# Second norm moved into the last stretch of the delta net, an order of steps for each unit, and attention by groups of four heads

## The chip, the cores and the metric

The kernel runs on one core of one Trainium2 chip. The metric is the device time of one execution in microseconds; the times are medians of several runs.

## The reference

Eight sequences of 512 tokens and 128 channels go through a layer norm, a gated delta net, a second layer norm, and a block of attention and experts. Cut to what matters:

```python
def reference(...):
    def _L0_attn_ref(...):                      # gated delta net: L=512, 12 heads, DK=64, DV=128
        q, k, v = (silu(causal_depthwise_conv(h @ W, conv)) for W, conv in ...)
        gk = -exp(A_log) * softplus(h @ Wgk + dt_bias)
        beta = sigmoid(h @ Wb + b_b)
        q, k = l2norm(q) * SCALE, l2norm(k)
        def step(S, (qt, kt, vt, bt, gt)):
            S = S * exp(gt)
            delta = (vt - einsum('bhk,bhkv->bhv', kt, S)) * bt
            S = S + einsum('bhk,bhv->bhkv', kt, delta)
            return S, einsum('bhk,bhkv->bhv', qt, S)
        o = o * rsqrt(mean(o * o) + 1e-5) * g_norm_weight * g * sigmoid(g)   # g = h @ Wg
        return o @ Wo
    def _L0_ffn_ref(X, ...):
        h = rmsnorm(X, norm1_w)
        attn = softmax((h @ wq) (h @ wk)^T * scale)   # 16 heads of 8, no mask
        X = X + (attn (h @ wv)) @ wo
        h2 = rmsnorm(X, norm2_w)
        ...                                     # top 2 of 8 experts and a shared one, SwiGLU
        return X + moe_out
    h = layernorm(x) * (1 + ca) + sa
    x = x + ga * _L0_attn_ref(h, ...)
    h = layernorm(x) * (1 + cb) + sb
    return x + gb * _L0_ffn_ref(h, ...)         # x: 8 x 512 x 128, float32
```

## The kernel before

Two sequences form a pair, and a hardware loop runs four pairs, one after the other, each through the same phases. The delta net of a pair is cut into four units (two halves of the time axis, six heads each); in every unit the projections, the short convolution, the key products and the triangular inverse come first, and a scan over four chunks of 64 tokens follows. Each engine has one instruction stream, put together from several generators that yield a mark before every step: the step with the lowest mark comes next, and the marks come from the table M, where all four entries of a row are alike. Each phase ends in a barrier of all engines, and the second norm is a phase of its own between the delta net and attention: two layer-norm halves of 128x512 on VectorE, with the powers on GpSimd, the transposes on TensorE and the copy to h1T on ScalarE.

Attention works in four quarters (a sequence and eight of its 16 heads). For a quarter, TensorE computes scores whose row maxima VectorE takes (16 reductions of 128x1024), the negative maxima are written into three spare columns of the queries, the queries are transposed again ("again"), and TensorE computes the transposed scores, which ScalarE exponentiates straight into the probabilities that the value matmuls read. The maxima of one quarter run beside the exponentials of the quarter before it.

Of the kernel before, what the change touches and what calls it, by code (L numbers as in the profile page):

```python
# [13 lines left out]
ALU = mybir.AluOpType  # L14
# [7 lines left out]
CK = 64  # L22
# [278 lines left out]
def merged(*streams):  # L301
# [13 lines left out]
M = dict(  # L315
    z_mm=(-8.1469, -8.1469, -8.1469, -8.1469), stat_mm=(0.061, 0.061, 0.061, 0.061),
    conv_mm=(-0.119, -0.119, -0.119, -0.119), tok_mm=(1.7178, 1.7178, 1.7178, 1.7178),
    v_mm=(1.6953, 1.6953, 1.6953, 1.6953), seg_mm=(3.7968, 3.7968, 3.7968, 3.7968),
    seg_step=(0.211, 0.211, 0.211, 0.211), key0_mm=(4.0478, 4.0478, 4.0478, 4.0478),
    key1_mm=(4.4441, 4.4441, 4.4441, 4.4441), key2_mm=(5.6874, 5.6874, 5.6874, 5.6874),  # L320
    kk0_mm=(5.0151, 5.0151, 5.0151, 5.0151), kk1_mm=(5.1514, 5.1514, 5.1514, 5.1514),
    sel_mm=(10.3134, 10.3134, 10.3134, 10.3134), x1_mm=(14.7828, 14.7828, 14.7828, 14.7828),
    y10_mm=(15.1142, 15.1142, 15.1142, 15.1142), y11_mm=(14.9736, 14.9736, 14.9736, 14.9736),
    x20_mm=(15.3112, 15.3112, 15.3112, 15.3112), x21_mm=(15.3656, 15.3656, 15.3656, 15.3656),
    y20_mm=(15.9932, 15.9932, 15.9932, 15.9932), y21_mm=(16.0727, 16.0727, 16.0727, 16.0727),
    turn0_mm=(2.8814, 2.8814, 2.8814, 2.8814), turn1_mm=(2.9166, 2.9166, 2.9166, 2.9166),
    out_mm=(3.3322, 3.3322, 3.3322, 3.3322), gate_mm=(-0.7209, -0.7209, -0.7209, -0.7209),
    state_mm=(-0.1367, -0.1367, -0.1367, -0.1367), solve_mm=(0.3521, 0.3521, 0.3521, 0.3521),
    update_mm=(0.7651, 0.7651, 0.7651, 0.7651), z_act=(-8.0908, -8.0908, -8.0908, -8.0908),
    stat_act=(-7.3906, -7.3906, -7.3906, -7.3906), conv_init=(0.328, 0.328, 0.328, 0.328),  # L330
    conv_silu=(1.032, 1.032, 1.032, 1.032), tok_out=(1.8925, 1.8925, 1.8925, 1.8925),
    v_out=(1.7244, 1.7244, 1.7244, 1.7244), squares=(-0.3688, -0.3688, -0.3688, -0.3688),
    seg_exp=(4.0987, 4.0987, 4.0987, 4.0987), key0_out=(4.423, 4.423, 4.423, 4.423),
    key1_out=(4.8643, 4.8643, 4.8643, 4.8643), key2_out=(5.8065, 5.8065, 5.8065, 5.8065),
    sel_out=(10.3181, 10.3181, 10.3181, 10.3181), x1_out=(14.4095, 14.4095, 14.4095, 14.4095),
    diagonal=(15.7327, 15.7327, 15.7327, 15.7327), x20_out=(15.7084, 15.7084, 15.7084, 15.7084),
    x21_out=(10.3951, 10.3951, 10.3951, 10.3951), y20_out=(16.2809, 16.2809, 16.2809, 16.2809),
    y21_out=(16.4635, 16.4635, 16.4635, 16.4635), gate_silu=(-0.4838, -0.4838, -0.4838, -0.4838),
    u_out=(0.5487, 0.5487, 0.5487, 0.5487), o_out=(1.1068, 1.1068, 1.1068, 1.1068),
    turn0_out=(3.2267, 3.2267, 3.2267, 3.2267), turn1_out=(-3.4163, -3.4163, -3.4163, -3.4163),  # L340
    z_vec=(0.0266, 0.0266, 0.0266, 0.0266), l_vec=(-3.5105, -3.5105, -3.5105, -3.5105),
    stat_vec=(-0.9815, -0.9815, -0.9815, -0.9815), taps=(0.716, 0.716, 0.716, 0.716),
    norms=(3.4652, 3.4652, 3.4652, 3.4652), normalise=(3.9649, 3.9649, 3.9649, 3.9649),
    kk0_out=(5.6922, 5.6922, 5.6922, 5.6922), kk1_out=(-2.1323, -2.1323, -2.1323, -2.1323),
    flip=(13.2709, 13.2709, 13.2709, 13.2709), y1_out=(15.4458, 15.4458, 15.4458, 15.4458),
    residual=(-0.2006, -0.2006, -0.2006, -0.2006), new_state=(1.5618, 1.5618, 1.5618, 1.5618),
    variance=(2.4085, 2.4085, 2.4085, 2.4085), gated=(-1.1568, -1.1568, -1.1568, -1.1568),
    projected=(3.7756, 3.7756, 3.7756, 3.7756), fixtures=(-0.2654, -0.2654, -0.2654, -0.2654),
    seg_in=(3.2893, 3.2893, 3.2893, 3.2893), decays=(4.5455, 4.5455, 4.5455, 4.5455),
    decay_step=(-12.5397, -12.5397, -12.5397, -12.5397), key_pow=(3.3572, 3.3572, 3.3572, 3.3572),  # L350
    key_ends=(4.8319, 4.8319, 4.8319, 4.8319), unit=(7.6011, 7.6011, 7.6011, 7.6011),
    substitute=(10.2318, 10.2318, 10.2318, 10.2318), sub_step=(0.1892, 0.1892, 0.1892, 0.1892),
    expand=(5.0185, 5.0185, 5.0185, 5.0185), o_square=(1.8805, 1.8805, 1.8805, 1.8805),
    o_norm=(1.9833, 1.9833, 1.9833, 1.9833), tail=(0, 0, 0, 0.8189))
# [5 lines left out]
def delta_net(nc, t):  # L360
# [13 lines left out]
    wide = p.sb("kq_tokens", [128, 2048])  # L374
# [14 lines left out]
    tk = wide[:, 0:2048].rearrange("p (n w c h d) -> p n w c h d", n=2, w=2, c=HALF, h=2)  # L389
# [7 lines left out]
    x2 = inv[:, 0:768].rearrange("p (g i) -> p g i", g=SU)  # L397

# [20 lines left out]
        "var_done", "rstd_done", "og_done", "on_ready", "oT_ps", "oT_done", "y_ps", "y_done", "scan_chain"))  # L419

# [26 lines left out]

    ring = []
# [12 lines left out]
    for g in range(CHUNKS):  # L461
        ring += [(after(g) + M[f"turn{j}_mm"][g // HALF], "turn", g, j) for j in range(2)]
        ring += [(after(g) + M["out_mm"][g // HALF], "out", g, 0)]
    latest = {}
# [9 lines left out]
    def emptied(eng, kind, u, n):  # L474
# [11 lines left out]
        elif kind == "key":  # L486
            eng.wait_ge(key_done, 9 * u + n + 1)
        elif kind == "kk":
            eng.wait_ge(kk_used, 6 * u + n + 1)
        elif kind == "sel":  # L490
            eng.wait_ge(a16_ok, u + 1)
        elif kind == "x1":
            eng.wait_ge(x1_ok, u + 1)
        elif kind == "y1":
            eng.wait_ge(y1_ok, 3 * u + (1 if n == 0 else 3))
        elif kind == "x2":
            eng.wait_ge(x2_ok, 2 * u + n + 1)
        elif kind == "turn":
            eng.wait_ge(oT_done, 2 * u + n + 1)
        elif kind == "out":  # L500
            eng.wait_ge(y_done, u + 1)
        else:
            eng.wait_ge(y2_ok, 4 * u + 2 * (n + 1))
# [14 lines left out]
    with nc.Block() as block:  # L518
        @block.tensor
        def _(pe):  # L520
# [130 lines left out]
            def local():  # L651
                for mark, kind, u, n in ring:
# [19 lines left out]
                    elif kind == "out":  # L672
                        projected(u)
                    else:
# [99 lines left out]

            def scan():
# [17 lines left out]
        def _(a):  # L793
# [46 lines left out]
            def transposed():  # L840
                for u in range(UNITS4):
                    for b in range(12):
                        yield P * u + b + M["tok_out" if b < 6 else "v_out"][u]
                        if b < 6:
# [6 lines left out]
                            a.activation(tk[:, k % 2, w, :, :, :].rearrange("p c h d -> p (c h d)"), bank("tok", u, b)[:, :],  # L851
                                         ACT.Copy).then_inc(tok_done, 1)
                            if w:
                                yield P * u + b + M["squares"][u]
                                a.wait_ge(tok_done, 6 * u + b + 1)
                                if k:
                                    a.wait_ge(key_ps, 3 * k - 1)
                                a.activation(sq[:, :, :].rearrange("p x d -> p (x d)"),
                                             tk[:, k % 2, :, :, :, :].rearrange("p w c h d -> p (w c h d)"),
# [105 lines left out]
            merged(gates(), convolutions(), activations(), transposed(), decays(), channels(), inverses(), scan(), outputs())  # L965

        @block.vector
        def _(ve):
# [76 lines left out]
            def normalise(u, n):  # L1045
# [9 lines left out]
                ve.tensor_tensor(kn[:, :, :, :], tk[:, k % 2, 0, :, :, :], bc(Q[:, 0, :, :].unsqueeze(3), *sh),  # L1055
                                 ALU.mult).then_inc(kn_done, 1)
                ve.tensor_tensor(qn[:, :, :, :], tk[:, k % 2, 1, :, :, :], bc(Co[:, 1, :, :].unsqueeze(3), *sh),
# [113 lines left out]
            merged(gates(), convolutions(), keys(), products(), inverses(), scan(), outputs())  # L1171

        @block.gpsimd
        def _(g_):
# [29 lines left out]
            def keys_values():  # L1204
                for u in range(UNITS4):
                    for n in range(3):
# [9 lines left out]
                        g_.tensor_tensor(qg[:, :, :, :], tk[:, k % 2, 1, :, :, :], bc(co[:, k % 2, 2, :, :].unsqueeze(3), *sh),  # L1216
                                         ALU.mult).then_inc(qg_done, 1)
                        if u >= 2 and n == 0:
                            g_.wait_ge(su_ps, su_count(HALF * (u - 1) - 1))
                        g_.tensor_tensor(kd[u % 2][:, :, n * 128:(n + 1) * 128].rearrange("p c (h d) -> p c h d", h=2),  # L1220
                                         tk[:, k % 2, 0, :, :, :], bc(co[:, k % 2, 0, :, :].unsqueeze(3), *sh),
# [53 lines left out]
            merged(fixtures(), decays(), keys_values(), inverses(), scan())  # L1275
    p.close()


def second_norm(nc, t):

    p = Phase(nc)
    sq, st = p.sb("sq_b", [128, TILES, HID]), p.sb("st_b", [128, 3, TILES])
    hn = p.sb("h_rms", [128, TILES, HID])
    half = lambda b: slice(b * HALF, (b + 1) * HALF)
    ps = p.ps("ps_b1", [128, 2, 512])
    vch, pow_in, pow_out, hn_ok, hT_ps, hT_ok, blank = (p.sem(n) for n in (
        "vch_b", "pow_in_b", "pow_out_b", "hn_ok", "h1T_ps", "h1T_ok", "slots_blank"))
    with nc.Block() as block:
        @block.gpsimd
        def _(g):  # L1290
            def raised(k):
                z = st[:, 1 + k // 2, half(k % 2)]
                g.wait_ge(pow_in, k + 1)
                g.tensor_tensor(z, z, t.mhalf[:, 0:HALF], ALU.pow).then_inc(pow_out, 1)

            def blanked(slots, s):
                e = slots[:, s, :, :].rearrange("p g (k d) -> p g k d", d=AD)
                g.memset(e[:, :, 5:8:2, :], 0.0).then_inc(blank, 1)

            blanked(t.kx, 0)  # L1300
            blanked(t.kx, 1)
            blanked(t.qs, 0)
            raised(0)
            blanked(t.qs, 1)
            g.wait_ge(blank, 2)
            for s in range(2):
                g.memset(t.kx[:, s, :, MAX_AT:MAX_AT + 3], 1.0).then_inc(blank, 1)
            raised(1)
# [753 lines left out]
```

## Time and profile before

| | |
|---|---|
| median of 3 runs | 3168.78 us (3160.31 to 3172.44) |
| the profiled execution: time, span | 3167.97 us, 3166.4 us |
| PE matmul busy | 2410.3 us (76%) |
| DVE busy | 1799.3 us (57%) |
| ACT busy | 1427.8 us (45%) |
| POOL busy | 1055.0 us (33%) |
| granted TensorE clock, mean | 0.854 |

The span is the profiled execution from its first to its last instruction. PE is TensorE, PEld its weight loads, DVE is VectorE, ACT is ScalarE, POOL is GpSimd; a busy time counts overlapping instructions once. In the first pair the delta net ends at about 532 us, the second norm at about 550 us and attention at about 687 us; the second norm of the last pair starts 2344.2 us after that of the first (its first instruction at 532.7 us and at 2876.9 us), so a pair takes about 781 us.

### The profile page before, as it was taken

How to read it: one execution, taken by the hardware profiler on the slowest of the kernel's cores; microseconds unless marked ns; L12 is line 12 of the kernel's file. 1: busy time of each engine (PE TensorE's matmuls, PEld its weight loads, DVE VectorE, ACT ScalarE, POOL GpSimd, SP SyncE). 2: the span in 40 equal slices, each digit the busy share in tenths (PEclk: the TensorE clock that was granted, in tenths of full speed). 3: DMA queues.
4: the chain of work that ended last, by engine and by line, in shares of the span. 5: the costliest groups of instructions: out<-in, count | busy, mean ns of one | idle time of the engine just before them, and what ended most of it. 6: DMA issues, size and time to landing. Idle time of an engine off the chain costs nothing. (4 is left out here: it accounts for less than half of the span.)

```text
span 3166.4 us, 75740 instructions
## 1 busy us (share of the span) xinstructions
PE 2410.3 (76%) x31971; PEld 1561.5 (49%) x32011; DVE 1799.3 (57%) x3700; ACT 1427.8 (45%) x2483; POOL 1055.0 (33%) x1397
## 2 busy tenths in 40 slices
PE   3688885779678887577967888758796788874878
PEld 1466664326446656422634666642363466663245
DVE  4566644745547564484554666357356557635735
ACT  3455531652444553265244455336424445533732
POOL 2464543100245454400034555440003446444000
PEclk9798877899878888788977898878797889887899
DMA  2000000010000000001000000000100000000010
GB/s 56 2 2 2 2 3 1 1 45 7 8 2 2 2 2 3 1 1 52 1 8 2 2 2 3 2 1 1 52 1 8 2 2 2 3 2 1 1 52 7
DMA packets 35724, 27.83 MB, mean 9 GB/s; under 512 B 5022, under 2 KB 34726, under 8 KB 35366
## 3 DMA queue, kind: packets, MB, share of 16 engines
q1 hardware_dynamic: 35366, 22.75, 2.7%
q8 instruction: 262, 4.29, 0.6%
q14 instruction: 96, 0.79, 0.1%
HBM read 20.65 MB, written 2.10 MB: 7 GB/s over the span
## 5 line engine op out<-in xcount | busy, mean ns | idle before, releaser
L1018 DVE SCALAR_TENSOR_TENSOR conv_acc<-conv_ps,taps,conv_acc 128x506 f32<-128x506 f32 (+2 forms) x576 | 428.5, 744 | 122.5 <-ACT conv_acc L820 111.1
L1624 DVE TENSOR_REDUCE row_max<-max_ps 128x2 f32<-128x1024 f32 x256 | 299.7, 1219 | 81.6 <-PE max_ps L1466 80.6
L1608 ACT ACTIVATE probs<-sT_ps 128x512 f32<-128x512 f32 x512 | 266.2, 612 | 68.9 <-PE sT_ps L1498 68.9
L545 PE MATMUL conv_ps<-hT,w_kqv 128*128 128x512 f32 x384 | 245.7, 726 | 2.3 <-issue 1.8
L1211 POOL TENSOR_TENSOR kq_ss<-kq_ss,minus_half 128x16 f32<-128x16 f32 x48 | 139.3, 2902 | 250.3 <-DVE kq_ss L1043 250.3
L1498 PE MATMUL sT_ps<-q_T,k_T 64*128 64x512 bf16 x512 | 171.2, 422 | 56.2 <-ACT probs L1608 43.6
L561 PE MATMUL work_ps<-ident,conv_out 128*128 128x128 f32 x768 | 132.4, 299 | 105.9 <-ACT conv_out L837 81.0
L1857 ACT ACTIVATE gate_silu<-gate_ps 128x512 f32<-128x512 f32 x144 | 85.6, 597 | 265.4 <-PE up_ps L1796 264.4
L837 ACT ACTIVATE conv_out<-conv_acc 128x512 f32<-128x512 f32 x192 | 120.3, 627 | 128.1 <-DVE conv_acc L1018 126.7
L561 PEld LDWEIGHTS work_ps<-ident,conv_out 128*128 128x128 f32 x768 | 91.7, 150 | 173.0 <-ACT conv_out L837 123.5
L1269 POOL TENSOR_TENSOR o_var<-o_var,minus_half 128x6 f32<-128x6 f32 x64 | 124.9, 1952 | 149.8 <-DVE o_var L1138 149.8
L939 ACT ACTIVATE gate<-us 128x384 f32<-128x384 f32 x128 | 58.9, 489 | 251.7 <-PE us L697 170.3
L1901 DVE TENSOR_TENSOR hidden<-up_ps,gate_silu 128x512 f32<-128x512 f32 x144 | 98.4, 690 | 128.0 <-ACT gate_silu L1857 127.6
L1712 POOL COPY x_ffn<-x 128x1024 f32<-128x1024 f32 x4 | 4.2, 1042 | 496.5 <-POOLq L58 496.5
L1127 DVE SCALAR_TENSOR_TENSOR state<-state,gam_all,us 128x128 f32<-128x128 f32 x336 | 91.7, 342 | 136.7 <-PE ks L753 136.7
L1512 PE MATMUL ctx_ps<-probs,v_and_one 128*32 128x512 f32 x1024 | 154.4, 678 | 9.3 <-ACT probs L1608 9.3
L1266 POOL TENSOR_TENSOR o_sq<-o_tile 128x768 f32<-128x768 f32 x64 | 93.9, 1468 | 200.9 <-ACT o_tile L952 126.6
L1794 PE MATMUL gate_ps<-h2T,gate_up_w 128*128 128x512 f32 x288 | 153.4, 615 | 3.0 <-DVE hidden L1901 3.0
L1805 PEld LDWEIGHTS down_ps<-down_w,hidden 128*128 128x128 f32 x1152 | 139.3, 192 | 32.5 <-issue 31.8
L772 PE MATMUL work_ps<-wo,o_T 128*128 128x128 f32 x768 | 133.9, 340 | 27.1 <-ACT o_T L962 20.0
L1796 PE MATMUL up_ps<-h2T,gate_up_w 128*128 128x512 f32 x288 | 150.0, 603 | 0.0
L1498 PEld LDWEIGHTS sT_ps<-q_T,k_T 64*128 64x128 bf16 x512 | 44.5, 96 | 203.5 <-ACT probs L1608 142.5
(341 smaller groups left out, 5476.1 us busy)
## 6 DMA issues: line engine op xcount, KB each, us to landing
gate_up_w<-in_L_ffn_e_gate SPq DMA_DIRECT2D x4, 1024.0 KB, 5.4
gate_up_w<-in_L_ffn_e_up SPq DMA_DIRECT2D x4, 1024.0 KB, 7.8
down_w<-in_L_ffn_e_down SPq DMA_DIRECT2D x8, 512.0 KB, 9.0
x<-in_L_attn_hidden_states SPq DMA_DIRECT2D x10, 256.0 KB, 4.1
out<-h_ffn SPq DMA_DIRECT2D x16, 128.0 KB, 2.5
w_kqv<-in_L_attn_Wv SPq DMA_DIRECT2D x1, 768.0 KB
wg<-in_L_attn_Wg SPq DMA_DIRECT2D x1, 768.0 KB
wo<-in_L_attn_Wo SPq DMA_DIRECT2D x1, 768.0 KB
```

The lines of the kernel that those rows point to most:

```text
L545: pe.matmul(conv(b), t.w[:, w * 128:(w + 1) * 128], t.hT[:, :, PAD + start:PAD + start + N], start=True, stop=True).then_inc(conv_ps, 1)
L561: m = pe.transpose(o[:, c * 128:(c + 1) * 128], sl[:, b % 2, c, :, :].rearrange("p s t -> p (s t)"), t.ident[:, :])
L772: m = pe.matmul(o[:, 0:HID], oT[:, h, :], t.wo[:, HU * ph + h, :], start=h == 0, stop=h == HU - 1)
L1018: ve.scalar_tensor_tensor(out=ac[:, b % 2, :, d:N], in0=conv(b)[:, :, 0:N - d], scalar=t.taps[:, w, j:j + 1], in1=ac[:, b % 2, :, d:N], op ...
L1211: g_.tensor_tensor(flat, flat, t.mhalf[:, 0:4 * HALF], ALU.pow).then_inc(rs_done, 1)
L1498: pe.matmul(sc[n % RING][:, :], t.kT[rows2[r], s, h2, keys * 128:(keys + 1) * 128], t.qT[rows2[r], s, h2, :], start=True, stop=True).then_ ...
L1512: last = pe.matmul(cx[32 * j:32 * j + 32, :], t.va[:, s, keys, 4 * g + j, :], pt[:, M % PR, j, :], start=keys == 0, stop=keys == TQ - 1)
L1608: a.activation(pt[:, M % PR, e, :], sc[n % RING][:, :], ACT.Exp).then_inc(exp_ok, 1)
L1624: v.tensor_reduce(mx[:, s, q, h:h + 2], mb[u % 2][:, :, :], AX, ALU.max).then_inc(max_ok, 1)
L1794: pe.matmul(gp[k % 3][:, :], t.wgu[:, e, 0, f * 128:(f + 1) * 128], t.h2T[:, b * 512:(b + 1) * 512], start=True, stop=True)
L1796: pe.matmul(up[k % 3][:, :], t.wgu[:, e, 1, f * 128:(f + 1) * 128], t.h2T[:, b * 512:(b + 1) * 512], start=True, stop=True).then_inc(gu_ps, 1)
L1805: m = pe.matmul(bank("down", n)[:, c * 128:(c + 1) * 128], hid[:, n % 2, f, c * 128:(c + 1) * 128], t.wdn[:, e, f, :], start=f == 0, stop= ...
```

## The change

The phase second_norm is gone. Its work stands in the delta net as a stream second() on each of four engines, in three parts (tiles 0 to 3, 4 to 6, and 7), each released by the scan's y_done of its last tile, with marks of its own (sec_a to sec_out), and with its transposes in the ring of the two working PSUM banks. Its scratch is the storage of the inverse, and the buffer of key and query tokens is replaced by the storage of h_ffn and h1T, which are allocated for the whole program. The blanking of the query and key slots, which GpSimd did in the second norm, is done at the start of attention, by VectorE; the ones beside the values stay with GpSimd. The table M has its own value for each unit (and for each quarter of the chunks). Attention goes by eight groups of four heads instead of four quarters of eight: 8 reductions before each return of the maxima into the queries, one "again" bank for each group, taken in a ring with the score banks, and a new order of scores, maxima and value matmuls on TensorE. The core of the diff:

```diff
@@ -313,45 +313,50 @@
 M = dict(
-    z_mm=(-8.1469, -8.1469, -8.1469, -8.1469), stat_mm=(0.061, 0.061, 0.061, 0.061),
-    conv_mm=(-0.119, -0.119, -0.119, -0.119), tok_mm=(1.7178, 1.7178, 1.7178, 1.7178),
-    v_mm=(1.6953, 1.6953, 1.6953, 1.6953), seg_mm=(3.7968, 3.7968, 3.7968, 3.7968),
...
+    z_mm=(-78.2879, -8.1469, -8.1469, -8.1469), stat_mm=(-0.1164, 0.061, 0.061, 0.061),
+    conv_mm=(0.6305, -0.2223, -0.256, -0.1183), tok_mm=(2.6143, 1.4398, 1.3496, 1.4441),
+    v_mm=(2.9695, 1.5872, 1.1781, 1.9293), seg_mm=(1.7143, 3.5346, 3.7431, 4.0493),
...
+    key1_mm=(-11.4924, -16.61, 4.4394, 4.1691), key2_mm=(6.3522, 4.8574, 5.4596, 5.4974),
...
+    kk0_mm=(5.6966, 4.6663, 5.171, 4.5648), kk1_mm=(-55.6389, -43.3412, -29.2412, -36.313),
...
+    turn0_mm=(2.9993, 2.8558, 2.2478, 0.2785), turn1_mm=(-46.4369, -26.0495, -26.0039, -53.4522),
...
+    state_mm=(-18.4427, -9.4242, -50.156, -97.5804), solve_mm=(0.6758, 0.2895, 0.233, 0.059),
...
+    u_out=(0.5629, 0.4875, 0.7051, 8.3768), o_out=(0.949, 1.5434, 1.7351, 10.3426),
...
+    sec_a=(-1.801, 2.7532, -13.2457, 0), sec_b=(-10.8285, -101.0813, -17.3942, 0),
+    sec_pow0=(17.4695, 50.5974, -18.1671, 0), sec_c=(-3.6967, -1.0457, -3.3841, 0),
+    sec_d=(-17.8632, -58.4714, -34.5457, 0), sec_pow1=(20.6445, -4.0329, 21.9466, 0),
+    sec_e=(5.3249, 10.5607, 2.7142, 0), sec_mm=(59.6655, 24.3565, -13.4919, 0),
+    sec_out=(21.5339, 56.7675, 13.7677, 0))
...
-    wide = p.sb("kq_tokens", [128, 2048])
-    tk = wide[:, 0:2048].rearrange("p (n w c h d) -> p n w c h d", n=2, w=2, c=HALF, h=2)
+    tk = [z[:, :, :].rearrange("p a b -> p (a b)").rearrange("p (w c h d) -> p w c h d", w=2, c=HALF, h=2) for z in (t.hf, t.h1T)]
...
+    nsq, hn = (inv[:, at:at + 1024].rearrange("p (c d) -> p c d", c=TILES) for at in (0, 1024))
+    nst = inv[:, 2048:2048 + 3 * TILES].rearrange("p (k c) -> p k c", k=3)
+    PARTS = [slice(0, HALF), slice(HALF, TILES - 1), slice(TILES - 1, TILES)]
...
+    def norm_at(u):
+        return after((CHUNKS - 3, CHUNKS - 2, CHUNKS - 1)[u]) + M["projected"][3]
...
+            def normed(u):
+                o = bank("nrm", u, 0)
+                pe.wait_ge(hn_ok, u + 1)
+                emptied(pe, "nrm", u, 0)
+                for k, c in enumerate(range(TILES)[PARTS[u]]):
+                    m = pe.transpose(o[:, k * 128:(k + 1) * 128], hn[:, c, :], t.ident[:, :])
+                m.then_inc(hT_ps, 1)
...
+            def second():
+                for u in range(len(PARTS)):
+                    yield norm_at(u) + M["sec_out"][u]
+                    a.wait_ge(hT_ps, u + 1)
+                    c0, c1 = PARTS[u].start, PARTS[u].stop
+                    a.activation(t.h1T[:, :, c0 * CK:c1 * CK].rearrange("p s (c t) -> p c s t", c=c1 - c0),
+                                 bank("nrm", u, 0)[:, 0:128 * (c1 - c0)].rearrange("p (c s t) -> p c s t", c=c1 - c0, s=2),
...
+            def second():
+                nlink = linker(ve, nch)
+                for u in range(len(PARTS)):
+                    cs = PARTS[u]
+                    nsh = [128, cs.stop - cs.start, HID]
+                    row = lambda m: bc(t.modbc[:, m * HID:(m + 1) * HID].unsqueeze(1), *nsh)
+                    x, h, z = t.x[:, cs, :], t.hf[:, cs, :], nsq[:, cs, :]
+                    mean, var, var2 = (nst[:, k, cs] for k in range(3))
+                    yield norm_at(u) + M["sec_a"][u]
+                    if u == 0:
+                        ve.wait_ge(sq_done, 3 * UNITS4)
+                        ve.wait_ge(kend_done, 3 * UNITS4)
+                        ve.wait_ge(qn_done, 3 * UNITS4)
+                        ve.wait_ge(y2_ps, 2 * UNITS4)
+                        ve.wait_ge(diag_act, 2 * UNITS4)
+                    ve.wait_ge(y_done, (2 * HALF, CHUNKS - 1, CHUNKS)[u])
+                    nlink(ve.tensor_reduce(mean, x, AX, ALU.add))
+                    nlink(ve.tensor_scalar(mean, mean, 1.0 / HID, None, ALU.mult))
+                    nlink(ve.tensor_tensor(h, x, bc(mean.unsqueeze(2), *nsh), ALU.subtract))
+                    yield norm_at(u) + M["sec_b"][u]
+                    nlink(ve.tensor_tensor(z, h, h, ALU.mult))
+                    nlink(ve.tensor_reduce(var, z, AX, ALU.add))
+                    ve.tensor_scalar(var, var, 1.0 / HID, 1e-5, ALU.mult, ALU.add).then_inc(pow_in, 1)
+                    yield norm_at(u) + M["sec_c"][u]
+                    ve.wait_ge(pow_out, 2 * u + 1)
+                    nlink(ve.tensor_tensor(h, h, bc(var.unsqueeze(2), *nsh), ALU.mult))
+                    nlink(ve.tensor_tensor(h, h, row(4), ALU.mult))
+                    nlink(ve.tensor_tensor(h, h, row(3), ALU.add))
+                    yield norm_at(u) + M["sec_d"][u]
+                    nlink(ve.tensor_tensor(z, h, h, ALU.mult))
+                    nlink(ve.tensor_reduce(var2, z, AX, ALU.add))
+                    ve.tensor_scalar(var2, var2, 1.0 / HID, 1e-6, ALU.mult, ALU.add).then_inc(pow_in, 1)
+                    yield norm_at(u) + M["sec_e"][u]
+                    ve.wait_ge(pow_out, 2 * u + 2)
+                    ve.tensor_tensor(hn[:, cs, :], h, bc(var2.unsqueeze(2), *nsh), ALU.mult).then_inc(hn_ok, 1)
+
+            merged(gates(), convolutions(), keys(), products(), inverses(), scan(), outputs(), second())
...
+            def second():
+                for u in range(len(PARTS)):
+                    for k in range(2):
+                        yield norm_at(u) + M[f"sec_pow{k}"][u]
+                        z = nst[:, 1 + k, PARTS[u]]
+                        g_.wait_ge(pow_in, 2 * u + k + 1)
+                        g_.tensor_tensor(z, z, t.mhalf[:, 0:PARTS[u].stop - PARTS[u].start], ALU.pow).then_inc(pow_out, 1)
...
-def second_norm(nc, t):
...
-    QUARTERS = [(s, hh) for s in range(2) for hh in range(2)]
-    PAIRS_Q = TQ * AH // 4
-    STEPS = 8
-    LAST = len(QUARTERS) * STEPS - 1
+    GROUPS = [(s, g) for s in range(2) for g in range(4)]
+    EACH = 2 * TQ
+    LAST = len(GROUPS) * TQ - 1
+    ring = []
+    for M in range(LAST + 1):
+        ring += [("again", M // TQ)] * (M % TQ == 0) + [("score", 4 * M + e) for e in range(4)]
+    place = {job: k for k, job in enumerate(ring)}
...
+            g.memset(t.va[:, :, :, :, AD:32], 1.0).then_inc(ones, 1)
...
             def again(i):
-                s, hh = QUARTERS[i]
+                s, g = GROUPS[i]
                 pe.wait_ge(neg_ok, i + 1)
-                if i:
-                    pe.wait_ge(exp_ok, 4 * STEPS * i)
-                else:
-                    pe.wait_ge(tr_ok, 3 * TQ)
-                    pe.wait_ge(x_ok, 4)
-                    pe.wait_ge(va_ok, 2)
-                for j in range(2):
-                    for q in range(TQ):
-                        for b in range(2):
-                            at = 8 * q + 4 * hh + 2 * j + b
-                            m = pe.transpose(again_bank(i, j)[:, 2 * q + b, :], blocks(s, 0)[:, at * 128:(at + 1) * 128],
-                                             t.identb[:, :])
-                    m.then_inc(again_ps, 1)
+                emptied(pe, "again", i)
+                for q in range(TQ):
+                    for b in range(2):
+                        at = 8 * q + 2 * g + b
+                        m = pe.transpose(as_blocks(score_bank("again", i))[:, 2 * q + b, :], blocks(s, 0)[:, at * 128:(at + 1) * 128], t.identb[:, :])
+                m.then_inc(again_ps, 1)
 
             def score(n):
                 M, e = divmod(n, 4)
                 if M > LAST:
...
-            for u in range(PAIRS_Q):
+            for u in range(EACH):
                 maxima(u)
-                if 2 <= u < 10:
-                    turned(2 * TQ + u - 2)
-            maxima(PAIRS_Q)
-            maxima(PAIRS_Q + 1)
+                turned(2 * TQ + u)
+            maxima(EACH)
+            maxima(EACH + 1)
             again(0)
-            maxima(PAIRS_Q + 2)
             for n in range(RING):
                 score(n)
-            maxima(PAIRS_Q + 3)
             for M in range(LAST + 1):
-                i, m = divmod(M, STEPS)
-                u = PAIRS_Q + 2 * M + 2
+                i, m = divmod(M, TQ)
+                u = EACH * (i + 1) + 2 + 2 * m
+                if not m:
+                    maxima(u)
                 score(4 * M + 3)
-                if m:
-                    maxima(u)
-                if m < STEPS - 1:
+                if m < TQ - 1:
                     score(4 * M + 4)
+                    maxima(u + 1)
                     score(4 * M + 5)
+                    maxima(u + 2)
                     score(4 * M + 6)
                     values(M)
-                    if m:
-                        maxima(u + 1)
                 else:
+                    maxima(u + 1)
+                    if i + 1 < len(GROUPS):
+                        again(i + 1)
                     values(M)
-                    maxima(u + 1)
-                    if i + 1 < len(QUARTERS):
-                        again(i + 1)
-                    maxima(u + 2)
                     for e in range(RING):
                         score(4 * M + 4 + e)
-                    maxima(u + 3)
 
...
+            for s in range(2):
+                for w in (1, 0):
+                    v.memset(eights(s, w)[:, :, 5:8:2, :], 0.0).then_inc(blank, 1)
+                    if w:
+                        v.wait_ge(blank, 3 * s + 1)
+                        v.memset(t.kx[:, s, :, MAX_AT:MAX_AT + 3], 1.0).then_inc(blank, 1)
...
-            for i in range(len(QUARTERS)):
-                for u in range(PAIRS_Q * i, PAIRS_Q * (i + 1)):
+            for i in range(len(GROUPS)):
+                for u in range(EACH * i, EACH * (i + 1)):
...
+        t.hf = sb("h_ffn", [128, TILES, HID])
+        t.h1T = sb("h1T", [128, 2, L])
...
-                t.hf = sb("h_ffn", [128, TILES, HID], c=a)
...
-                    second_norm(nc, t)
                     attention(nc, t)
```

## Rows read from the trace of the kernel before

**Rows 1.** Timeline of TensorE, first pair: start us, us, line, operation, count, [idle before].

```profile
528.01 2.93 PE L772 MATMUL work_ps<-wo,o_T 128*128 128x128 f32 x12 [0.58 <-ACT o_T L962]
547.25 1.11 PE L1346 MATMUL ps_b<-ident,h_rms 128*128 128x128 f32 x4 [16.31 <-DVE h_rms L1340]
...
551.73 4.71 PE L1519 MATMUL max_ps<-wqkv,h1T 128*128 128x128 f32 x24 [1.77 <-PEq L58]
```

**Rows 2.** Timeline of VectorE and ScalarE, around the first exponentials of the first pair.

```profile
569.15 18.19 DVE L1624 TENSOR_REDUCE row_max<-max_ps 128x2 f32<-128x1024 f32 x16 [0.53 <-PE max_ps L1466]
...
590.01 1.94 ACT L1583 ACTIVATE q_T<-sT_ps 128x1024 bf16<-128x1024 bf16 x2 [9.65 <-PE sT_ps L1483]
...
593.26 3.54 ACT L1608 ACTIVATE probs<-sT_ps 128x512 f32<-128x512 f32 x7
```

**Rows 3.** Windows: busy us (count) of PE, PEld, DVE, ACT, POOL; PE clock; DMA.

```profile
420.00:532.00 112.00, 83.91 (x1519) 70.66 (x1519) 39.69 (x99) 31.72 (x65) 44.54 (x51) 0.76 0.01 2
...
593.00:630.00 37.00, 30.76 (x195) 7.76 (x194) 26.05 (x27) 28.10 (x54) 0.00 (x0) 0.95 0.00 1
```

More of the change, by code:

```diff
@@ L322 @@
[L322 to L333, printed above, removed]
@@ L419, in delta_net @@
         "var_done", "rstd_done", "og_done", "on_ready", "oT_ps", "oT_done", "y_ps", "y_done", "scan_chain"))
+    nch, pow_in, pow_out, hn_ok, hT_ps, h1_ok = (p.sem(n) for n in (
+        "norm_chain", "norm_pow_in", "norm_pow_out", "hn_ok", "h1T_ps", "h1T_ok"))
     sh = [128, HALF, 2, DK]
@@ L463, in delta_net @@
         ring += [(after(g) + M["out_mm"][g // HALF], "out", g, 0)]
+    ring += [(norm_at(u) + M["sec_mm"][u], "nrm", u, 0) for u in range(len(PARTS))]
     latest = {}
@@ L501, in emptied @@
             eng.wait_ge(y_done, u + 1)
+        elif kind == "nrm":
+            eng.wait_ge(h1_ok, u + 1)
         else:
@@ L963, in outputs @@
                                      ACT.Copy).then_inc(oT_done, 1)
-            merged(gates(), convolutions(), activations(), transposed(), decays(), channels(), inverses(), scan(), outputs())
+            def second():
[5 more added lines that the diff above has]
+                                 bank("nrm", u, 0)[:, 0:128 * (c1 - c0)].rearrange("p (c s t) -> p c s t", c=c1 - c0, s=2),
+                                 ACT.Copy, scale=t.n1w[:, 0:1]).then_inc(h1_ok, 1)
+            merged(gates(), convolutions(), activations(), transposed(), decays(), channels(), inverses(), scan(), outputs(),
+                   second())
         @block.vector
@@ L1418, in turn_bank, with score_bank, emptied @@
         return tb[n % 4 if n < 2 * TQ else n % 2]
-    def again_bank(i, j):
-        return as_blocks(sc[(4 * STEPS * i + 1 + j) % RING])
+    def score_bank(kind, n):
+        return sc[place[kind, n] % RING]
+    def emptied(eng, kind, n):
+        k = place[kind, n]
+        if k >= RING:
+            kind, n = ring[k - RING]
+            eng.wait_ge(exp_ok if kind == "score" else again_ok, n + 1)
+        else:
+            eng.wait_ge(*((x_ok, 4), (va_ok, 2), (tr_ok, 3 * TQ))[k])
+    blank, ones = (p.sem(n) for n in ("slots_blank", "ones_ok"))
     with nc.Block() as block:
@@ L1436, in turned @@
                     s, w, q = 0, n % 2, n // 2
+                    if not q:
+                        pe.wait_ge(blank, 2 + w)
                     pe.wait_ge((q0_ok, slots_ok)[w], 1)
@@ L1444, in turned @@
                     pe.wait_ge(slots_ok, 2 + w)
+                    if not q:
+                        pe.wait_ge(blank, 4 + 2 * w)
                     if n == 2 * TQ + 1:
@@ L1490, in score @@
                     return
-                i, m = divmod(M, STEPS)
-                s, hh = QUARTERS[i]
-                h2, r, keys = 4 * hh + 2 * (m // TQ) + e // 2, e % 2, m % TQ
-                if m == 0 or m == TQ:
-                    pe.wait_ge(again_ok, 2 * i + 1 + (e >= 2 or m == TQ))
-                if n >= RING:
-                    pe.wait_ge(exp_ok, n - RING + 1)
-                pe.matmul(sc[n % RING][:, :], t.kT[rows2[r], s, h2, keys * 128:(keys + 1) * 128], t.qT[rows2[r], s, h2, :],
+                i, keys = divmod(M, TQ)
+                s, g = GROUPS[i]
+                h2, r = 2 * g + e // 2, e % 2
+                if not keys and not e:
+                    pe.wait_ge(again_ok, i + 1)
+                emptied(pe, "score", n)
+                pe.matmul(score_bank("score", n)[:, :], t.kT[rows2[r], s, h2, keys * 128:(keys + 1) * 128], t.qT[rows2[r], s, h2, :],
                           start=True, stop=True).then_inc(sc_ps, 1)
             def values(M):
-                i, m = divmod(M, STEPS)
-                s, hh = QUARTERS[i]
-                g, keys = 2 * hh + m // TQ, m % TQ
+                i, keys = divmod(M, TQ)
+                s, g = GROUPS[i]
                 pe.wait_ge(exp_ok, 4 * (M + 1))
@@ L1510, in values @@
                         pe.wait_ge(tr_ok, 3 * TQ)
+                        pe.wait_ge(ones, 1)
                 for j in range(4):
@@ L1578, in copied_again @@
             def copied_again(i):
[L1579 to L1584 removed]
+                s, g = GROUPS[i]
+                a.wait_ge(again_ps, i + 1)
+                a.activation(t.qT[:, s, 2 * g:2 * g + 2, :].rearrange("p b (q t) -> p q b t", q=TQ),
+                             as_blocks(score_bank("again", i)).rearrange("p (q b) t -> p q b t", q=TQ), ACT.Copy).then_inc(again_ok, 1)
             def context(G):
```

178 lines of the change are left out of this document (53 added, 125 removed).

## The prediction

> Three places change in each of the four pairs. The first is the seam between delta net and attention. TensorE finishes the last output projection near 530.9 us and starts attention's first matmul at 551.73 us, and in between it waits 16.31 us for the norm's VectorE chain [rows 1]. About half of that can go: tiles 0 to 6 can be normalised while the last chunks' serial chain leaves VectorE idle (39.69 us busy of 112 [rows 3]), and one barrier goes. What stays on the path is tile 7: some thirteen small VectorE steps, two powers, a transpose and a copy, estimated at 7 to 8 us since the wait of 16.31 us holds the same chain for two halves of four tiles, beside the crossing. Of 20.8 us some 10 go, 40 us over four pairs.
>
> The second is attention's start. ScalarE waits 9.65 us for the transposed queries, which wait for 16 reductions of 18.19 us in all [rows 2]. With eight the first exponential comes about 9 us earlier, and after the last maxima only 16 exponentials follow instead of 32. The gain is limited by the stretch behind it, where TensorE is busy 30.76 us of 37 and ScalarE 28.10 [rows 3], so not all of it lasts: 9 us a pair, 36 us. The blanking on VectorE falls into a wait and costs nothing.
>
> The third is the delta net's order, some 510 us of a pair. No row tells its sign; a granted clock of 0.76 and idle engines in its last stretch [rows 3] leave room, and I count 6 us a pair, 24 us, as the least certain term.
>
> Sum: 3168.8 - 40 - 36 - 24 = 3069 us; I give 3065.
>
> The strongest way to end slower: the new order puts steps that are not ready ahead of ready ones on the in-order engines and costs 25 us or more a pair, which outweighs both other gains, for about 3195 us. The range holds between a neutral or slightly harmful order and one that gives 20 us a pair.

## The result, and the profile after

The changed kernel takes 3049.62 us (median of 4 runs, 3046.78 to 3054.62), the kernel before 3170.61 us in the runs taken with it (3160.31 to 3181.7). The ratio is 0.962, with a 95% interval from 0.9584 to 0.9655: 121 us less.

The profiled execution of the change took 3054.62 us. The page of the change, its span and its busy times:

```profile
span 3053.0 us, 75788 instructions
...
PE 2377.0 (78%) x31979; PEld 1557.6 (51%) x32011; DVE 1836.9 (60%) x3872; ACT 1439.9 (47%) x2495; POOL 1047.2 (34%) x1381
```

The busy times differ from those before by 1 to 2% (TensorE 33 us less, VectorE 38 us more); what went is mainly time in which the engines waited. Starts of five instructions mark the stretches of a pair: the first convolution matmul, the last addition to x in the delta net, the first copy of attention's projections on ScalarE, the table load that ScalarE does just ahead of the first exponential (it stands for the start of the exponentials wherever the span of a pair's exponentials is given), and the first copy of the phase behind attention on GpSimd. Read from the traces and added over the four pairs (the fifth row over the three that have a next pair):

| stretch | before, us | after, us | difference |
|---|---|---|---|
| delta net: first convolution to last addition to x | 1906.6 | 1918.4 | +11.8 |
| seam: last addition to x to first copy of the projections | 90.0 | 41.6 | -48.4 |
| attention up to its exponentials | 153.3 | 114.3 | -39.0 |
| attention from there to the next phase | 428.1 | 391.3 | -36.8 |
| experts and the next pair's start | 408.2 | 407.3 | -0.9 |

Attention as a whole gives 75.8 us and the seam 48.4; the delta net takes 11.8 back. Together with the last row that is 113.3 of the 113.4 us between the two spans.

The seam of the second pair after, in the timeline of TensorE, answers to [rows 1]:

```profile
1276.94 2.93 PE L790 MATMUL work_ps<-wo,o_T 128*128 128x128 f32 x12 [0.58 <-ACT o_T L988]
1279.66 1.06 PE L798 MATMUL work_ps<-ident,inverse_work 128*128 128x128 f32 x4
1282.23 0.55 PE L798 MATMUL work_ps<-ident,inverse_work 128*128 128x128 f32 x3 [1.51 <-DVE inverse_work L1241]
1287.17 0.47 PE L798 MATMUL work_ps<-ident,inverse_work 128*128 128x128 f32 x1 [4.39 <-DVE inverse_work L1241]
1289.20 3.11 PE L1526 MATMUL max_ps<-wqkv,h1T 128*128 128x128 f32 x13 [1.56 <-PEq L58]
```

From the end of the last output projection (1279.87 us) to attention's first matmul there are now 9.3 us. What is left is the seven transposes of tiles 0 to 6 with a wait of 1.51 us, 4.39 us of waiting for tile 7's norm on VectorE, and the crossing of the phase. Part 1 (tiles 4 to 6) is not out of the way in time: in this pair its last steps hold VectorE until 1280.56 us, when the last output projection has been done for 0.7 us, and its closing product, with a wait of 0.44 us for GpSimd, stands between the last addition to x and tile 7's norm.

The start of attention after, timelines of VectorE and ScalarE in the first pair, answers to [rows 2]. The reductions stand in pieces of 3, 2 and 3 instead of one run of 16, and the wait for the transposed queries is 2.54 us instead of 9.65:

```profile
553.42 3.49 DVE L1624 TENSOR_REDUCE row_max<-max_ps 128x2 f32<-128x1024 f32 x3 [0.53 <-PE max_ps L1481]
557.29 2.36 DVE L1624 TENSOR_REDUCE row_max<-max_ps 128x2 f32<-128x1024 f32 x2 [0.38 <-PE max_ps L1481]
560.13 3.49 DVE L1624 TENSOR_REDUCE row_max<-max_ps 128x2 f32<-128x1024 f32 x3 [0.48 <-PE max_ps L1481]
...
566.12 1.02 ACT L1583 ACTIVATE q_T<-sT_ps 128x1024 bf16<-128x1024 bf16 x1 [2.54 <-PE sT_ps L1492]
...
568.45 3.66 ACT L1608 ACTIVATE probs<-sT_ps 128x512 f32<-128x512 f32 x7
```

The last stretch of the delta net and attention's exponentials in windows (columns as in [rows 3]; the last three rows are the first, the second and the last of the eight groups of the second pair):

```profile
1161.00:1281.00 120.00, 87.56 (x1753) 71.02 (x1751) 57.39 (x137) 37.08 (x76) 52.14 (x74) 0.80 0.01 2
...
1317.90:1329.70 11.80, 10.69 (x56) 2.20 (x56) 8.61 (x12) 9.10 (x17) 0.00 (x0) 0.71 0.01 1
1329.70:1341.60 11.90, 10.61 (x73) 2.64 (x72) 10.74 (x15) 9.82 (x19) 0.00 (x0) 1.00 0.00 1
...
1400.80:1412.60 11.80, 8.91 (x56) 2.21 (x56) 0.26 (x2) 9.74 (x19) 0.00 (x0) 1.00 0.01 2
```

From the second group to the last TensorE has the full granted clock (1.00), in all four pairs. In the kernel before, windows of an eighth of the second pair's exponentials show 0.87 behind a turn from one quarter to the next, and again in the last quarter:

```profile
1421.10:1433.90 12.80, 10.77 (x65) 2.94 (x65) 8.04 (x8) 9.78 (x18) 0.00 (x0) 0.87 0.00 0
1433.90:1446.70 12.80, 10.70 (x75) 2.65 (x75) 10.96 (x11) 9.56 (x19) 0.00 (x0) 1.00 0.01 1
1446.70:1459.50 12.80, 9.12 (x55) 2.37 (x47) 1.32 (x6) 8.64 (x16) 0.00 (x0) 0.87 0.00 0
```

### The profile page after: what moved, and what is told of

Its sections match the earlier page's. It is cut to its first block and busy times, and to the rows that moved or that the text cites. A ratio compares the mean times of both kernels' runs of the same rounds, so it can differ in the third digit from the quotient of the medians.

```text
span 3053.0 us, 75788 instructions
## 1 busy us (share of the span) xinstructions
PE 2377.0 (78%) x31979; PEld 1557.6 (51%) x32011; DVE 1836.9 (60%) x3872; ACT 1439.9 (47%) x2495; POOL 1047.2 (34%) x1381
## 5 line engine op out<-in xcount | busy, mean ns | idle before, releaser
L1624 DVE TENSOR_REDUCE row_max<-max_ps 128x2 f32<-128x1024 f32 x256 | 303.8, 1221 | 41.5 <-PE max_ps L1481 39.6
L561 PE MATMUL conv_ps<-hT,w_kqv 128*128 128x512 f32 x384 | 252.6, 745 | 9.4 <-DVE conv_acc L1054 5.2
L846 ACT ACTIVATE conv_acc<-conv_ps,taps 128x512 f32<-128x512 f32 x192 | 131.5, 685 | 156.6 <-PE conv_ps L561 155.9
L577 PE MATMUL work_ps<-ident,conv_out 128*128 128x128 f32 x768 | 141.9, 315 | 70.6 <-ACT conv_out L863 48.9
L1183 DVE TENSOR_TENSOR o_sq<-work_ps,mod_rows 128x128 f32<-128x128 f32 x64 | 18.6, 290 | 288.9 <-PE work_ps L790 288.9
L1505 PE MATMUL sT_ps<-q_T,k_T 64*128 64x512 bf16 x512 | 159.1, 401 | 41.5 <-ACT probs L1608 29.1
L1266 POOL TENSOR_TENSOR seg_rhs<-g,tri 128x512 f32<-128x512 f32 x48 | 50.3, 1048 | 396.5 <-DVE g L1025 241.7
L577 PEld LDWEIGHTS work_ps<-ident,conv_out 128*128 128x128 f32 x768 | 102.6, 161 | 132.3 <-ACT conv_out L863 68.1
L715 PE MATMUL us<-wg,h_tiles 128*128 128x384 f32 x256 | 115.3, 579 | 55.3 <-DVE state L1163 55.3
L1505 PEld LDWEIGHTS sT_ps<-q_T,k_T 64*128 64x128 bf16 x512 | 36.8, 94 | 236.6 <-ACT probs L1608 188.2
```

The lines of the kernel that those rows point to most:

```text
L561: pe.matmul(conv(b), t.w[:, w * 128:(w + 1) * 128], t.hT[:, :, PAD + start:PAD + start + N], start=True, stop=True).then_inc(conv_ps, 1)
L577: m = pe.transpose(o[:, c * 128:(c + 1) * 128], sl[:, b % 2, c, :, :].rearrange("p s t -> p (s t)"), t.ident[:, :])
L846: a.activation(ac[:, b % 2, :, :], conv(b), ACT.Copy, scale=t.taps[:, w, PAD:PAD + 1]).then_inc(conv_init, 1)
L1505: pe.matmul(score_bank("score", n)[:, :], t.kT[rows2[r], s, h2, keys * 128:(keys + 1) * 128], t.qT[rows2[r], s, h2, :], start=True, stop=T ...
L1624: v.tensor_reduce(mx[:, s, q, h:h + 2], mb[u % 2][:, :, :], AX, ALU.max).then_inc(max_ok, 1)
```

## The experiments

Six kernels were run, in two sets. The kernel before took 3159.51 us (13 runs) beside the first four and 3152.1 us (13 runs) beside the last two; a ratio is to the kernel before of the same set, and the change was timed in a set of its own. The theory: attention's gain is its own; within it the smaller group gives the early start and the finer interleaving the shorter steps; the second norm's steps lengthen the end of the scan; the new order brings nothing.

### Attention alone

The kernel before with the changed attention; the second norm keeps its phase and only loses the blanking. In short:

```diff
 # the kernel before
-def attention(nc, t):            # quarters of eight heads
+def attention(nc, t):            # as in the change
...
-            blanked(t.kx, 0)     # and the other blankings in second_norm
```

> The kernel before with the attention of the change alone: groups of four heads, the finer interleaving, and the blanking moved to VectorE; the second norm stays a phase of its own and the delta net keeps its order. Theory: the 19 us a pair that attention is shorter in the two traces (from the first copy of the projections to the next phase) are attention's own, so 76 us go: about 3094 us, 3086 to 3102, and the first exponential comes about 9 us sooner and the exponentials span 94 to 95 us instead of 102. Rival: a good part of it is lent by the shorter gap ahead of attention, since TensorE's granted clock after the gap was 0.80 before and 0.92 after; then 3108 to 3125 us.

Measured: 3090.33 us, ratio 0.9786 (0.9749 to 0.9824), which is 67.6 us of 3159.51. In all four pairs the exponentials span 94.5 to 94.6 us, and attention takes 126.5 to 126.8 us, although the gap ahead of it (22.2 us) is nearly that of before (22.5 us). The gain is attention's own; nothing of it is lent by the seam.

### The changed kernel with the old interleaving

```diff
 if m < TQ - 1:
-    score(4 * M + 4)
     maxima(u + 1)
-    score(4 * M + 5)
-    maxima(u + 2)
-    score(4 * M + 6)
+    score(4 * M + 4)
+    score(4 * M + 5)
+    score(4 * M + 6)
     values(M)
+    maxima(u + 2)
```

> The changed kernel with one thing undone: in every step but the last of a group the two pairs of maxima stand where they stood before, one ahead of the three scores and one behind the value matmuls, instead of one after each score; the groups of four heads stay. Theory: the finer interleaving is worth the difference between the steps of 2.61 us before and 2.39 us after, for 21 of the 32 steps of a pair, 4.6 us a pair: 18 us slower than the change, about 3068 us, 3060 to 3077, and the steps are back at 2.6 us. Rival: the steps are shorter because of the smaller groups or the clock: within 5 us of the change, 3045 to 3055 us.

Measured: 3106.53 us, ratio 0.9837 (0.9808 to 0.9866). Both numbers missed, the rival's and the theory's: against the change the old interleaving costs 57 us by the medians and some 69 us by the two ratios, not 18. The exponentials start as early as in the change but span 107.8 to 110.7 us, so attention takes 140 to 144 us: groups of four heads with the old interleaving win little over quarters of eight (143 us in three pairs, 152 us in one). Only a part of that is the clock. Two groups with the turn between them take 22.7 us at a clock of 1.00, from the first exponential to the last, where the change takes 21.0 us; at clocks of 0.79 to 0.93 they take 24.2 to 26.0 us. ScalarE's timeline of the second pair shows one slow group and one undisturbed one:

```profile
1385.72 2.58 ACT L1608 ACTIVATE probs<-sT_ps 128x512 f32<-128x512 f32 x5
1390.35 2.07 ACT L1608 ACTIVATE probs<-sT_ps 128x512 f32<-128x512 f32 x4 [2.05 <-PE sT_ps L1505]
...
1400.20 2.58 ACT L1608 ACTIVATE probs<-sT_ps 128x512 f32<-128x512 f32 x5
1403.31 2.07 ACT L1608 ACTIVATE probs<-sT_ps 128x512 f32<-128x512 f32 x4 [0.54 <-PE sT_ps L1505]
```

The step of the undisturbed group takes 2.61 us (4 exponentials of 2.07 and a wait of 0.54), as expected. The slow one waits 2.05 us. TensorE's timeline shows its turn (the transposes of the next group's queries with their maxima, then the group's first scores) and what comes behind it, and then the same for the undisturbed group:

```profile
1382.05 0.62 PE L1492 MATMUL sT_ps<-ident_bf,q_slots 128*128 128x128 bf16 x8 [0.77 <-DVE q_slots L1637]
...
1386.39 1.09 PE L1505 MATMUL sT_ps<-q_T,k_T 64*128 64x512 bf16 x2 [0.59 <-ACT probs L1608]
1387.42 1.93 PE L1519 MATMUL ctx_ps<-probs,v_and_one 128*32 128x512 f32 x8
...
1396.53 0.62 PE L1492 MATMUL sT_ps<-ident_bf,q_slots 128*128 128x128 bf16 x8 [0.78 <-DVE q_slots L1637]
...
1400.87 0.88 PE L1505 MATMUL sT_ps<-q_T,k_T 64*128 64x512 bf16 x2 [0.59 <-ACT probs L1608]
1401.67 1.07 PE L1519 MATMUL ctx_ps<-probs,v_and_one 128*32 128x512 f32 x8
```

The same eight value matmuls take 1.93 us in the one and 1.07 us in the other: in the one TensorE runs at the lower of its two levels (1.2 instead of 2.4 GHz). The waits in the two turns are the same (0.77 or 0.78, 0.32 and 0.59 us), so their length alone does not decide. Of the 28 turns between groups in the four pairs 16 are followed by such a fall. In the change none of 28 is; its turns wait 0.32, 0.32 and 0.38 us (the last of a pair 0.5 to 0.6 us three times), and the value matmuls behind them take 1.06 to 1.07 us:

```profile
614.87 0.62 PE L1492 MATMUL sT_ps<-ident_bf,q_slots 128*128 128x128 bf16 x8 [0.32 <-DVE q_slots L1637]
...
619.21 0.39 PE L1505 MATMUL sT_ps<-q_T,k_T 64*128 64x512 bf16 x1 [0.38 <-ACT probs L1608]
...
620.01 1.06 PE L1519 MATMUL ctx_ps<-probs,v_and_one 128*32 128x512 f32 x8
```

### The kernel before with the finer interleaving alone

```diff
-if m:
-    maxima(u)
 if m < STEPS - 1:
     score(4 * M + 4)
+    if m:
+        maxima(u)
     score(4 * M + 5)
+    if m:
+        maxima(u + 1)
     score(4 * M + 6)
     values(M)
-    if m:
-        maxima(u + 1)
 else:
+    maxima(u)
```

> The kernel before with one thing done: in every step but the last of a quarter each pair of maxima stands behind one score instead of ahead of and behind them all; quarters of eight heads stay. Theory: the steps with maxima fall from 2.61 to 2.39 us, some 21 in a pair, 4.6 us: 18 us faster, about 3150 us, 3142 to 3158. Rival: nothing is won without the smaller groups, since the turn of a quarter takes up what the steps give or since it was the clock: 3163 to 3173 us.

Measured: 3158.09 us, ratio 1.0005 (0.9988 to 1.0021). The rival holds in the ratio; the numbers of both were worked out from a slower kernel before. Yet the steps with maxima did fall to 2.39 us, and the maxima ended earlier; the last quarter, in which there are no maxima, gave it all back. Two windows of the second pair, one from the third quarter and one over the last:

```profile
1416.50:1429.20 12.70, 10.73 (x67) 2.41 (x67) 9.98 (x9) 11.13 (x23) 0.00 (x0) 1.00 0.00 0
...
1441.80:1467.20 25.40, 22.93 (x84) 3.08 (x83) 0.00 (x0) 15.58 (x31) 0.00 (x0) 0.53 0.00 1
```

At a granted clock of 0.53 its steps take 3.70 us, from one start of four exponentials to the next, with 1.63 us of waiting in each, as ScalarE's timeline of the quarter shows; from its first exponential to its last there are 27.1 us, where the kernel before took 20.8 us in the same pair:

```profile
1440.48 1.09 ACT L1609 ACTIVATE probs<-sT_ps 128x512 f32<-128x512 f32 x2
...
1446.14 2.06 ACT L1609 ACTIVATE probs<-sT_ps 128x512 f32<-128x512 f32 x4 [1.63 <-PE sT_ps L1498]
1449.84 2.06 ACT L1609 ACTIVATE probs<-sT_ps 128x512 f32<-128x512 f32 x4 [1.63 <-PE sT_ps L1498]
...
1467.54 0.60 ACT L1609 ACTIVATE probs<-sT_ps 128x512 f32<-128x512 f32 x1 [0.32 <-PE sT_ps L1498]
```

In the four pairs the last quarter takes 25.8 to 28.4 us here, at clocks of 0.53 to 0.61. The kernel before, with the same work in that quarter, takes 20.8 to 21.9 us at 0.85 to 0.92 in three pairs, but 28.4 us at 0.54 in its third: little work does not bring the clock down every time.

### The finer interleaving alone, with work added to the last quarter

To tell the clock from the waits, score matmuls that nobody reads were added to the last quarter of the kernel of the last section. By the code and by the count of TensorE's instructions they are 32 a pair, not 24: the last step has 8 more than the expectation counts.

```diff
 if u >= len(QUARTERS) * PAIRS_Q:
+    if u >= len(QUARTERS) * PAIRS_Q + 4:
+        pe.wait_ge(max_ok, len(QUARTERS) * PAIRS_Q)
+        for r in range(2):
+            pe.matmul(mb[u % 2][:, r, :], t.qT[rows2[r], 0, u % 4, 0:128],
+                      t.kT[rows2[r], 0, u % 4, :], start=True, stop=True)
     return
```

> The kernel before with the finer interleaving alone, as in the run that won nothing, and beside it 24 further score matmuls of sequence 0 in steps 2 to 7 of the last quarter of each pair, two behind each of two scores as the maxima of the other quarters stand; nobody reads what they write. Theory: the finer interleaving alone wins nothing because in the last quarter, which has no maxima, TensorE's granted clock falls to 0.50 to 0.57 and the quarter takes about 25 us; with the added matmuls the clock stays near 1.00, the quarter takes 20 to 21 us although TensorE has more to do, and the kernel is 16 to 20 us faster than the finer interleaving alone: a ratio to before of 0.993 to 0.996. Rival: the last quarter is long because of what it waits for, not because of the clock; then the added matmuls cost time or nothing: a ratio of 1.000 to 1.005.

Measured: 3134.39 us, ratio 0.9921 (0.9893 to 0.9948): with more to do, the kernel is 0.0084 of before faster than without it, some 26 us by the ratios and 24 by the medians. The same two views of the last quarter of the second pair:

```profile
1433.40:1455.50 22.10, 20.13 (x114) 4.34 (x114) 0.00 (x0) 17.61 (x34) 0.00 (x0) 0.85 0.00 1
```

```profile
1434.09 1.09 ACT L1614 ACTIVATE probs<-sT_ps 128x512 f32<-128x512 f32 x2
...
1450.76 2.07 ACT L1614 ACTIVATE probs<-sT_ps 128x512 f32<-128x512 f32 x4 [0.32 <-PE sT_ps L1503]
1453.15 2.07 ACT L1614 ACTIVATE probs<-sT_ps 128x512 f32<-128x512 f32 x4 [0.32 <-PE sT_ps L1503]
...
1455.54 0.60 ACT L1614 ACTIVATE probs<-sT_ps 128x512 f32<-128x512 f32 x1 [0.32 <-PE sT_ps L1503]
```

From its first exponential to its last the quarter takes 21.5 us instead of 27.1 (21.5 to 21.7 us in the four pairs), and its later steps 2.39 us. The clock over it is 0.85, short of the 1.00 expected. So the clock made the quarter long: with more work in TensorE's stream ScalarE's waits fell from 1.63 to 0.32 us once the clock was up.

### The changed kernel with the old order

```diff
 M = dict(
-    z_mm=(-78.2879, -8.1469, -8.1469, -8.1469), ...
+    z_mm=(-8.1469, -8.1469, -8.1469, -8.1469), ...
...
-    sec_a=(-1.801, 2.7532, -13.2457, 0), sec_b=(-10.8285, -101.0813, -17.3942, 0), ...
+    sec_a=(-1.2, 1.1, 0.1, 0), sec_b=(-1.1, 1.15, 0.12, 0), ...
```

> The changed kernel with the table M of before in every row but those of the second norm, whose marks are set so that its steps stand on each engine between the same steps of the scan as in the change. Theory: the new order as a whole brings nothing, and the 4 us a pair by which the last three chunks of the scan are longer (41 us instead of 37) come from the second norm's steps on VectorE that stand ahead of chunk 13's and 15's: 3044 to 3060 us, the last three chunks still near 41 us. Rival A: the new order of the last quarter itself makes them longer: about 3034 us, 3026 to 3042, the last three chunks near 37 us. Rival B: the new order pays for the norm elsewhere in the delta net: over 3062 us.

Measured: 3058.92 us, ratio 0.9692 (0.9663 to 0.9721). The delta net of the four pairs takes 1920.4 us in its trace, that of the change 1918.4. From chunk 12's addition to x to chunk 15's, the last three chunks of the scan take 40.3 to 41.9 us, near the change (40.9 to 41.5 us) and not as before (37.0 to 38.6 us). So it is the second norm's steps that lengthen them, under either order. In the change, VectorE's timeline shows how: the chain of part 0 ends at 499.97 us, and only then come the addition to x of chunk 13 and the state of chunk 14:

```profile
491.80 0.68 DVE L1223 TENSOR_REDUCE inverse_work<-x 128x4 f32<-128x512 f32 x1
...
499.80 0.17 DVE L1238 TENSOR_SCALAR inverse_work<-inverse_work 128x4 f32<-128x4 f32 x1
499.87 0.28 DVE L1183 TENSOR_TENSOR o_sq<-work_ps,mod_rows 128x128 f32<-128x128 f32 x1
500.19 0.29 DVE L1184 TENSOR_TENSOR x<-x,o_sq 128x128 f32<-128x128 f32 x1
500.40 1.63 DVE L1163 SCALAR_TENSOR_TENSOR state<-state,gam_all,us 128x128 f32<-128x128 f32 x6
```

TensorE, whose output projection of chunk 13 ended at 497.92 us, waits for that state for 4.16 us; at the same place of the kernel before (the second fence) it waits 0.20 us:

```profile
496.32 1.60 PE L790 MATMUL work_ps<-wo,o_T 128*128 128x128 f32 x12
502.09 1.84 PE L715 MATMUL us<-wg,h_tiles 128*128 128x384 f32 x4 [4.16 <-DVE state L1163]
```

```profile
504.24 1.60 PE L772 MATMUL work_ps<-wo,o_T 128*128 128x128 f32 x12
506.04 1.56 PE L697 MATMUL us<-wg,h_tiles 128*128 128x384 f32 x4 [0.20 <-DVE state L1127]
```

All in all merging the norm pays: the change with the old order is 31.4 us faster than the one with the changed attention alone (3090.33 us, same set), from which it differs only by the merged norm.

### The new order alone

The kernel before with the new table M, without the second norm's marks; the diff is that of the table in the change.

> The kernel before with the new table M alone, without the marks of the second norm; the second norm stays a phase and attention stays as it was. Theory: the new order as a whole brings nothing: in the traces the scan is level at chunk 12 in the four pairs together, and with the old order put back the delta net of the profiled run took as long. A ratio to before of 0.997 to 1.003, and the last three chunks take 37 us as before. Rival A: it is worth the 0.7% by which the measured ratios of the change and of the change with the old order stand apart: 0.990 to 0.995. Rival B: it is harmful in the last three chunks, which then take 39 us or more: 1.002 to 1.006.

Measured: 3158.51 us, ratio 1.0012 (0.9989 to 1.0034); the last three chunks take 37.8 to 37.9 us, and the delta net 1900.8 us in the four pairs, against 1906.6 before. By itself the new order brings nothing that can be measured. The 0.7% between the ratio of the change and that of the change with the old order is not explained by it: the two stem from different sets of runs, and their profiled spans (3053.0 and 3054.3 us) are level, though the one is the slowest of its four runs and the other the fastest of its own. Whether the order is worth anything up to that 0.7% beside the merged norm stays open.

## Why the prediction came near, and which of its steps failed

The forecast was 3065 us with a range from 2995 to 3120 us; 3049.62 us were measured. That the total came so near is luck: two terms missed in opposite directions. In the traces attention gave 75.8 us where 36 were counted, and the delta net took 11.8 us where 24 were to be won.

**The main cause of the outcome is attention.** Put into the kernel before by itself, the changed attention brings a ratio of 0.9786 (0.9749 to 0.9824), 67.6 us of the 121. In the traces attention is 75.8 us shorter over the four pairs. About 8 of these come from one pair of the kernel before, whose exponentials spanned 109.1 us instead of 102: its last quarter took 28.4 us at a granted clock of 0.54, where that of the other pairs took 20.8 to 21.9 us at 0.85 to 0.92. Moving the second norm into the delta net is worth 31.4 us beside that: with the new attention the kernel took 3090.33 us without the move and, under the old order, 3058.92 us with it, in one set of runs.

**The seam between delta net and attention: right, a little small.** Between the delta net's last output projection and attention's first matmul TensorE lost 20.8 us in the first pair before; the prediction counted on saving 10 of them in each pair, with 7 to 8 us left for the last tile's norm. After the change 9.3 us are left, read in the second pair. From the last addition to x to the first copy of attention's projections the seam fell from 22.5 to 10.4 us in every pair, 12.1 us. The last tile's chain took 6.8 us in the second pair, from the start of the last addition to x to the end of the transpose (1280.88 to 1287.64 us); 0.9 us of it is the end of the norm of tiles 4 to 6, which stands ahead of it on VectorE.

**A cost that the prediction called free.** It said that tiles 0 to 6 can be normalised while the scan's chain leaves VectorE idle. Idle share is not free time at the right place: in the first pair the norm's chain for tiles 0 to 3 stands on VectorE ahead of chunk 13's addition to x and chunk 14's state and holds both until 499.9 us, so that TensorE waits 4.16 us for the state, where it waited 0.20 us before. The last three chunks of the scan took 37.0 to 38.6 us before and take 40.9 to 41.5 us now, 15.6 us more over the four pairs, about a third of what the seam gave. With the old order and the norm's steps in the same place they took 40.3 to 41.9 us too; with the new order and no norm in the scan 37.8 to 37.9 us. So it is the norm's steps.

**Attention's start: right.** With 8 instead of 16 reductions ahead of the first transposed queries the first exponential was forecast 9 us earlier; it came 9.8 us earlier on average (39.0 us over the four pairs).

**Attention's later part: the step that failed.** The prediction said that the gain is limited by the stretch behind the start, where TensorE and ScalarE are both busy, so that not all of it lasts. Its 36 us are the whole early start all the same, with nothing given back and nothing won behind it. In place of giving back, that stretch gave another 36.8 us, with the slow pair's 8: the exponentials of a pair span 94.6 us instead of 102. The prediction had given the new interleaving of scores, maxima and value matmuls (one pair of maxima behind each score, instead of one ahead of three scores and one behind the value matmuls) no term at all. Three runs show what it does, and that it works only together with the smaller groups:

- The change with the old interleaving, in groups of four: 3106.53 us, ratio 0.9837 against 0.962, which is 57 us slower by the medians and 69 by the ratios. The exponentials span 107.8 to 110.7 us, and the early start is lost again.
- The kernel before with the finer interleaving, in quarters of eight: ratio 1.0005, nothing won, although the steps with maxima fall from 2.61 to 2.39 us.
- The same with 32 score matmuls a pair, which nobody reads, added to the last quarter: ratio 0.9921, faster with more work.

TensorE's granted clock has a part in all three. With the finer interleaving alone TensorE had less to do in the quarter that has no maxima; in the second pair its clock stood at 0.53 there (near its lower level, 1.2 GHz), and eight value matmuls took 1.93 us instead of 1.07. With the added work the clock of that quarter was 0.85, and from its first exponential to its last it took 21.5 us instead of 27.1. Groups of four with the old interleaving are slower at the full clock too (two groups with their turn take 22.7 us, in the change 21.0), and at clocks of 0.79 to 0.93 they take 24.2 to 26.0 us. A turn is what TensorE does between two groups: it transposes the next queries with their maxima and computes the first scores. With the old interleaving it waits 0.78, 0.32 and 0.59 us in most turns, and behind 16 of 28 the clock falls; in the change it waits 0.32, 0.32 and 0.38 us in most, and behind none of 28 does it fall, so that the clock is 1.00 from the second group to the last in all four pairs. In the change also only the last 16 exponentials of a pair have no maxima beside them, instead of 32. The Trainium skill, page "TensorE: Matmul & The Clock Gate", section "A second HAM failure mode: psum-queue depth-cycling", tells of a kernel whose TensorE idles briefly between groups of matmuls and goes to and fro between the two levels, at a cost in throughput. The 1.93 and 1.07 us for the same eight matmuls here agree with that. That the clock explains the last quarter is shown by the added work. That the shorter waits at the turns are what keeps it up in the change is read from the rows and was not tested by itself; turns with the same waits were followed by a fall or not, so that something else has a part in it.

**The order of the delta net: no gain shown where 24 us were counted.** The prediction gave 6 us a pair on no row, as its least certain term. With the new order alone the kernel took 3158.51 us, ratio 1.0012 (0.9989 to 1.0034). Putting the old order back into the change left the delta net at 1920.4 us against 1918.4 in the traces; its measured ratio, 0.9692 against 0.962 from another set of runs, leaves up to 0.7% open.

The sum, as it came out in the traces: seam -48.4, attention -75.8, delta net +11.8 (15.6 more in the last three chunks, 3.8 less up to chunk 12), against the forecast of -40, -36 and -24. The strongest way to be slower that the prediction named was an order that puts unready steps ahead of ready ones. Something near it did occur, in the small: the norm's chain for tiles 0 to 3, most of it ready, stands on VectorE ahead of steps that TensorE waits for.

## What to carry to other kernels

Work moved into another engine's idle time goes where the instruction stream puts it: look up which waited-for step stands behind it, since a share of idle time says nothing about that. Where a TensorE loop is paced by a neighbour, spread its independent matmuls between the paced ones and keep the turns short: here none of the change's turns, with waits of 0.3 to 0.6 us, was followed by a fall of the clock, and 16 of 28 turns of the old interleaving, most with waits of 0.8 and 0.6 us, were followed by half the clock, which cost more than the waits (a group's exponentials then took 11.3 us instead of 9.8). That the waits are the cause was not tested. Two changes that win little or nothing apart can win together, so test the pair as well as the parts.

## What was not expected of the hardware

Adding 32 matmuls that nobody reads to a pair made a kernel faster, 3134.39 us against 3158.09 in another set of runs (ratios to before 0.9921 and 1.0005): TensorE's granted clock over a quarter with little to do rose from 0.53 to 0.85. In the change a subtraction of 128x384 on VectorE, in the norm of tiles 4 to 6, took 1.83 us (at 1273.34 us in the second pair), where the products of that size behind it took 0.56; it ran beside a GpSimd multiplication of 128x768 (1273.30 us, 1.47 us). It was so in all four pairs. The cause was not tested.
